# A graph kernel's first gather by tiles of edges instead of by visits

### What is the reference?

```python
h = jnp.maximum(_layernorm(x, axis=-1), 0.0)
# layer 0
seg_sum = segment_sum(h[src], dst); counts = segment_sum(1, dst)
h_neigh = seg_sum / jnp.maximum(counts, 1.0)[:, None]
x = x + concatenate((h, h_neigh), axis=1) @ W_left + b_left + h @ W_right
# layer 1: attention over the same edges
h = jnp.maximum(_layernorm(x, axis=-1), 0.0)
hn = normalised(h @ W.T + b) * 1.5 * sigmoid(h @ mag_w.T + mag_b)
scores = hn[src] @ a_s + hn[dst] @ a_t          # softmax over each receiver
agg = segment_sum(hn[src] * attn[:, None], dst)
x = x + clipped(expmap0(hn + agg))
```

### What does the change do?

The first gather fetches each tile once, in groups of 16 tiles (the first of 11), into a ring of 64 places. Visits stay in groups of 17. Setup computes, for each visit, its tile's place in the ring, and for each of the four slots the count of landings that the visits up to it need; and for each group of tiles the count of products after which all its places are free. TensorE loads the place of every visit into a register and, once a group, four landing counts; GpSimd loads one freeing count a group of tiles and waits for that many products. Setup also builds a table of the senders of tiles beside that of visits: two masked copies of the senders on VectorE, and products with one-hot matrices in the place of transposes. The second gather still goes by visits; its table of senders is stored later than before. The diff, cut to its core:

```diff
+            def tile_places():
+
+                for q in range(SLOTS):
+                    own.mark(nc.vector.tensor_scalar(vplace_i[:, q, :], vpos, float(1 + FRONT + PLACES - TG * q), None, ALU.add))
...
+                nc.vector.tensor_scalar(voff[:, 3:2 + SLOTS, :], vplace[:, 1:SLOTS, :], float(16 * TG), None, ALU.max)\
+                    .then_inc(s_to_pe, 1)
+            def tile_matches():
...
+                for tiles, match in ((tile_a, match_a), (tile_b, match_b)):
+                    for j in range(VC):
+                        nc.vector.tensor_scalar(match[:, j * P:(j + 1) * P], iota[:, :], tiles[:, j:j + 1], None, ALU.is_equal)\
+                            .then_inc(s_match, 1)
             def senders():
                 dve.wait_ge(s_vsrc, VC * 16)
-                nc.vector.tensor_copy(v_src, v_src_i).then_inc(s_to_pe, 1)
+                own.step(nc.vector.tensor_copy(v_src, v_src_i))
+                for j in range(VC):
+                    at = slice(j * P, (j + 1) * P)
+                    own.mark(nc.vector.scalar_tensor_tensor(v_own[:, at], iota[:, :], vfrom[:, j:j + 1], v_src[:, at],
+                                                            ALU.is_ge, ALU.mult))
+                own.wait()
+                for j in range(VC):
+                    at = slice(j * P, (j + 1) * P)
+                    nc.vector.scalar_tensor_tensor(v_own[:, at], iota[:, :], vto[:, j:j + 1], v_own[:, at],
+                                                   ALU.is_lt, ALU.mult).then_inc(s_own, 1)
...
+        def tile_gathers(pool, table, width, s_idx, s_rows, s_done):
+
+            def group(k, first):
+                for i in range(first, TG):
+                    at = (k * TG + i) * RW
+                    pool.indirect_dma_start(ring[:, at:at + width], None, table,
+                                            bass.IndirectOffsetOnAxis(idx_st[k][:, i:i + 1], 0)).then_inc(s_rows[k], 16)
+
+            def turn(r, k, g):
+                pool.wait_ge(s_idx[k], r * 16 + 16)
+                freed = pool.value_load(freed_at[0:1, bass.ds(g - SLOTS, 1)], min_val=1, max_val=VISITS)
+                pool.wait_ge(s_blocks, 2)
+                pool.wait_ge(s_done, freed)
+                group(k, 0)
+
+            for k in range(SLOTS):
+                pool.wait_ge(s_idx[k], 16)
+                group(k, FRONT if k == 0 else 0)
+            with pool.Fori(1, FULL) as r:
+                for k in range(SLOTS):
+                    turn(r, k, r * SLOTS + k)
+            for g in range(FULL * SLOTS, GROUPS):
+                turn(FULL, g - FULL * SLOTS, g)
...
+        def tile_place(eng, k, i):
+            return nc.s_assert_within(eng.value_load(off_st[k][0:1, 1, i:i + 1]), 0, (PLACES - 1) * RW,
+                                      skip_runtime_bounds_check_because="setup counts places 0 to PLACES - 1")
...
             def group(r, k, g):
                 n = visits_of(g)
                 a, b = rank(r, k, LAG), rank(r, k, LAG + 1)
-                pe.wait_ge(s_rows0[k], r * (GV * 16) + n * 16)
...
+                    landed = [pe.value_load(need_st[k][0:1, q:q + 1], min_val=FIRST_LANDED, max_val=16 * TG * (FULL + 1))
+                              for q in range(SLOTS)]
+                    at = tile_place(pe, k, 0)
+                    for q in range(SLOTS):
+                        pe.wait_ge(s_rows0[q], landed[q])
                 for i in range(n):
+                    if i > 0:
+                        at = tile_place(pe, k, i)
...
                     pe.wait_ge(s_hot0, g * GV + (i + 1))
                     pe.wait_ge(s_acc0, g * GV + (i + 1))
-                    nc.tensor.matmul(psum[VB[(k + i) % VIS]][:, 0:ACW], hot_of(k, i),
-                                     rows[:, k, i * RW:i * RW + ACW], start=True, stop=True).then_inc(s_prod0, 1)
+                    nc.tensor.matmul(psum[VB[(k + i) % VIS]][:, 0:ACW], hot_of(k, i), ring[:, bass.ds(at, ACW)],
+                                     start=True, stop=True).then_inc(s_prod0, 1)
...
-                gathers(pool, table0, D, s_free0, s_idx0, s_rows0)
+                tile_gathers(pool, table0, D, s_idx0, s_rows0, s_prod0)
```

More of the change, by code:

```diff
@@ L26, in build_program @@
     GROUPS = BLOCKS
+    TG = 16
+    FRONT = GROUPS * TG - TILES
     LAST_VISITS = VISITS - (GROUPS - 1) * GV
@@ L30, in build_program @@
     SLOTS = 4
+    PLACES = SLOTS * TG
+    FIRST_LANDED = 16 * (TG - FRONT)
     LAG = 2
@@ L36, in build_program @@
     NO_NODE = 20000
+    assert 0 <= FRONT < TG and PLACES == 64
+    assert all(GV * (g + 1) - 1 + FRONT < TG * (g + 2) for g in range(SLOTS - 1))
     assert D == 2 * P and BLOCKS <= P and 0 < LAST_VISITS <= GV and LAST_VISITS >= 11
@@ L62, in build_program @@
     visit_src = dram("visit_src", (P, VP), i32)
+    tile_src = dram("tile_src", (P, VP + TG), i32)
     visit_loc = dram("visit_loc", (P, VP))
-    visit_off = dram("visit_off", (1, VP), i32)
+    visit_off = dram("visit_off", (2 + SLOTS, VP), i32)
     visit_run = dram("visit_run", (4, VP))
@@ L120, in build_program @@
         cols = in_acc(32)
-        vk = in_acc(VC * 3).rearrange("p (j c) -> p j c", c=3)
+        NQ = 5
+        vk = in_acc(VC * NQ).rearrange("p (j c) -> p j c", c=NQ)
         vpos = in_acc(VC)
@@ L129, in build_program @@
         prev = in_acc(2 * VC).rearrange("p (q j) -> p q j", q=2)
-        voff = in_acc(VC)
+        voff = in_acc((2 + SLOTS) * VC).rearrange("p (q j) -> p q j", j=VC)
+        vplace = in_acc(SLOTS * VC).rearrange("p (q j) -> p q j", j=VC)
+        vplace_i = in_acc(SLOTS * VC, i32).rearrange("p (q j) -> p q j", j=VC)
+        vrest = in_acc(SLOTS * VC).rearrange("p (q j) -> p q j", j=VC)
+        vrest_i = in_acc(SLOTS * VC, i32).rearrange("p (q j) -> p q j", j=VC)
+        vtile = in_acc(VC)
+        vfrom = in_acc(VC)
+        vto = in_acc(VC)
+        tile_a = in_acc(VC)
+        tile_b = in_acc(VC)
+        upto = in_acc(BLOCKS)
+        upto_lim = in_acc(BLOCKS)
+        upto_row = in_acc(BLOCKS)
+        v_own = in_acc(VP)
+        t_idx_i = in_acc(VP, i32)
+        match_a = in_acc(VP)
+        match_b = in_acc(VP)
+        iota_i = in_acc(P, i32)
         voff_i = in_acc(P, i32)
@@ L161, in build_program @@
         recv = sb("recv", [P, BLOCKS])
-        last_edge = sb("last_edge", [P, BLOCKS], i32)
         number = sb("number", [P, BLOCKS])
         shift_edge = sb("shift_edge", [P, BLOCKS])
+        last_edge = shift_edge[:, :].bitcast(i32)
+        freed_at = sb("freed_at", [1, BLOCKS], i32)
         block_of = sb("block_of", [1, BLOCKS], i32)
@@ L218, in build_program @@
         loc_st = [sb(f"loc_st{k}", [P, GV]) for k in range(SLOTS)]
-        off_st = [sb(f"off_st{k}", [1, GV], i32) for k in range(SLOTS)]
+        off_st = [sb(f"off_st{k}", [1, 2, GV], i32) for k in range(SLOTS)]
+        need_st = [sb(f"need_st{k}", [1, SLOTS], i32) for k in range(SLOTS)]
         node_st = [sb(f"node_st{k}", [P, 2, GV]) for k in range(SLOTS)]
@@ L259, in build_program @@
         s_idx = sem("s_idx")
+        s_match = sem("s_match")
+        s_own = sem("s_own")
+        s_idx2 = sem("s_idx2")
         s_loc = sem("s_loc")
@@ L279, in build_program @@
         s_from_pe = sem("s_from_pe")
-        TO_PE = {"rows ahead": 1, "block ends": 2, "ranks": 3, "visit steps": 4, "acc offsets": 5, "senders": 6,
-                 "receivers": 7, "visits ahead": 8, "runs": 9}
+        TO_PE = {"rows ahead": 1, "block ends": 2, "ranks": 3, "visit steps": 4, "acc offsets": 5, "receivers": 6,
+                 "visits ahead": 7, "runs": 8}
         FROM_PE = {"rows ahead": 1, "block sizes": 2, "order": 3, "visits": 4, "weights": 6, "acc offsets": 7, "senders": 8,
-                   "receivers": 12, "visits ahead": 16, "runs": 17}
+                   "receivers": 12, "visits ahead": 16, "runs": 17, "visit senders": 18}
         s_free0 = [sem(f"s_free0{k}") for k in range(SLOTS)]
         TABS0 = 3
+        TABS1 = 3
+        METAS0 = 3
         def chunk_of(table, c):
@@ L341, in sp_setup @@
             sp.wait_ge(s_idx, len(QUADS))
[L342 removed]
+            sp.dma_start(tile_src[:, FRONT:FRONT + VP], t_idx_i).then_inc(s_tabs0, 16)
             sp.wait_ge(s_loc, len(QUADS))
@@ L411, in pe_setup @@
                              start=True, stop=True)
-            nc.tensor.matmul(psum[3][0:BLOCKS, 2:4], ranked_d[0:BLOCKS, :], cols[0:BLOCKS, 9:11], start=True, stop=True)
+            nc.tensor.matmul(psum[3][0:BLOCKS, 2:5], ranked_d[0:BLOCKS, :], cols[0:BLOCKS, 9:12], start=True, stop=True)
+            nc.tensor.matmul(psum[3][0:BLOCKS, 5:6], ranked[0:BLOCKS, 1:BLOCKS + 1], cols[0:BLOCKS, 3:4],
+                             start=True, stop=True)
             nc.tensor.matmul(psum[4][0:1, 0:BLOCKS], pidx[0:BLOCKS, :], ranked[0:BLOCKS, 1:BLOCKS + 1],
@@ L417, in pe_setup @@
             pe.wait_ge(s_to_pe, TO_PE["visit steps"])
+            nc.tensor.matmul(psum[7][0:1, 0:BLOCKS], ones[0:BLOCKS, 0:1], upto[0:BLOCKS, :], start=True, stop=True)
```

(142 more changed lines are left out.)

21 lines of the change are left out of this document (11 added, 10 removed).

### What does the profiler show before the change?

One profiled execution on the slowest core, in us unless ns is written; L12 is line 12 of the kernel. 1 busy time (PEld: TensorE's weight loads), 2 busy tenths in 40 slices (PEclk: granted clock), 3 DMA queues, 4 the chain that ended last, 5 costly groups with the idle time before them and its releaser, 6 DMA issues. The chain is left out here.

```text
span 4518.2 us, 68464 instructions
## 1 busy us (share of the span) xinstructions
PE 2953.7 (65%) x9580; PEld 2008.9 (44%) x9580; DVE 2534.9 (56%) x8850; ACT 1818.8 (40%) x5295; POOL 3283.8 (73%) x3457
## 2 busy tenths in 40 slices
PE   1467766776776677677647677667777767767740
PEld 1255555555555555555434444444444444444420
DVE  6566666666666666666535445444445444444558
ACT  4111111111111111111246656656656666666656
POOL 3677777777777777777477777777777777777755
PEclk8677777777777777777767777877777787777775
DMA  7544444444444444444344444444444444444449
GB/s 255 148 132 131 129 130 133 129 129 134 130 128 132 131 129 130 133 129 129 90 109 109 109 109 109 109 109 109 109 109 109 109 109 109 109 109 110 109 113 270
DMA packets 355096, 571.32 MB, mean 126 GB/s; under 512 B 150159, under 2 KB 244230, under 8 KB 354754
## 3 DMA queue, kind: packets, MB, share of 16 engines
q0 software_dynamic: 163392, 438.99, 36.3%
q1 hardware_dynamic: 128610, 63.26, 5.5%
q10 hardware_dynamic: 62784, 66.45, 4.3%
HBM read 512.65 MB, written 57.36 MB: 126 GB/s over the span
## 5 line engine op out<-in xcount | busy, mean ns | idle before, releaser
L763 POOL DMA_INDIRECT ring<-table,idx_st x3320 | 3149.3, 949 | 1116.4 <-issue 1116.4
L1248 PE MATMUL bank<-ring,onehot 128*128 128x257 f32 x3320 | 1303.5, 529 | 197.7 <-ACT onehot L1304 197.3
L1412 DVE SCALAR_TENSOR_TENSOR acc<-acc,fcol,bank 128x257 f32 x1660 | 800.0, 482 | 560.3 <-PE bank L1248 454.2
L1052 DVE TENSOR_TENSOR acc<-acc,bank 128x257 f32 x1660 | 700.6, 422 | 675.3 <-PE bank L963 576.4
L1304 ACT ACTIVATE onehot<-work,wcol,nwcol 128x128 f32<-128x128 f32 x1660 | 801.9, 483 | 544.4 <-DVE acc L1412 522.4
L963 PE MATMUL bank<-ring,onehot 128*128 128x257 f32 x1760 | 670.1, 514 | 494.7 <-DMA ring<-table,idx_st 352.6
L1248 PEld LDWEIGHTS bank<-ring,onehot 128*128 128x128 f32 x3320 | 755.0, 254 | 528.3 <-ACT onehot L1304 340.5
L963 PEld LDWEIGHTS bank<-ring,onehot 128*128 128x128 f32 x1760 | 410.9, 253 | 665.2 <-issue 566.1
L963 PE MATMUL bank<-ring,extra 128*128 128x257 f32 x1560 | 530.1, 455 | 188.9 <-DVE acc L1052 188.9
L1297 ACT ACTIVATE work<-iota,loc_st 128x128 f32<-128x128 f32 x1660 | 634.3, 388 | 15.0 <-ACT nwcol L1288 0.2
L963 PEld LDWEIGHTS bank<-ring,extra 128*128 128x128 f32 x1560 | 320.6, 224 | 312.2 <-issue 275.4
(11 more groups left out here) (249 smaller groups left out, 2484.9 us busy)
## 6 DMA issues: line engine op xcount, KB each, us to landing
ring<-table,idx_st POOLq DMA_INDIRECT x3320, 2.8
table<-work ACTq DMA_DIRECT2D x98, 129.0 KB, 2.9
ring<-in_x SPq DMA_DIRECT2D x14, 896.0 KB, 6.8
table<-ring ACTq DMA_DIRECT2D x14, 896.0 KB, 5.1
mid<-work ACTq DMA_DIRECT2D x98, 128.0 KB, 3.4
ring<-table SPq DMA_DIRECT2D x14, 896.0 KB
ring<-mid SPq DMA_DIRECT2D x14, 896.0 KB, 7.4
work<-table ACTq DMA_DIRECT2D x97, 128.0 KB
```

Source lines behind the costliest of these rows:

```text
L763: pool.indirect_dma_start(rows[:, k, i * RW:i * RW + width], None, table, bass.IndirectOffsetOnAxis(idx_st[k][:, i:i + 1], 0)).then_inc(s_ ...
L1052: nc.vector.tensor_tensor(at, at, psum[VB[(k + i) % VIS]][:, 0:ACW], ALU.add).then_inc(s_acc0, 1)
L1248: nc.tensor.matmul(psum[VB[(k + i) % VIS]][:, 0:ACW], onehot[(k + i) % 4][:, :], rows[:, k, i * RW:i * RW + ACW], start=True, stop=True).t ...
L1412: nc.vector.scalar_tensor_tensor(at, at, fcol[u][:, i:i + 1], psum[VB[(k + i) % VIS]][:, 0:ACW], ALU.mult, ALU.add).then_inc(s_acc1, 1)
```

### How fast was the old version?

| what | value |
| --- | --- |
| time, median of 3 (lowest to highest) | 4515.7 us (4515.4 to 4517.6) |
| profiled execution: its own time, its span | 4520.05 us, 4518.2 us |
| busy share: POOL (GpSimd), PE (TensorE), DVE (VectorE), ACT (ScalarE) | 73%, 65%, 56%, 40% |
| first indirect gather, last one | 125.2 us, 4333.0 us |
| 1000 to 2100 us (first gather): indirect gathers, POOL busy, PE busy, DVE busy | 877, 833 us, 774 us, 689 us |
| 1000 to 2000 us: TensorE's wait for landing rows | 160.5 us, 45 times |

### What did the forecast say?

The prediction took GpSimd to set the first gather's pace: 121 us gained, less 15 (count loads), 10 (setup) and 6 (small blocks), gives 90 us, so 4426 us, 8 times in 10 between 4395 and 4490 us.

### What happened to the run time?

The kernel needs nearly the same time, 0.49% more.

The changed kernel takes 4538.8 us (median of 5 runs, 4533.8 to 4543.7) against 4515.7 us before: a ratio of 1.0049 with a 95% interval of 1.0038 to 1.0060, so 23 us slower. Its profiled execution has a span of 4541.9 us.

What follows compares the result with a forecast made beforehand.

Steps and rivals of the forecast that it cites:

- the consumers cap the gain among the small blocks: First gather, small blocks: GpSimd needs under 19 us a group there, so TensorE and VectorE may limit the gain; 6 us cost.
- GpSimd sets the pace, and 97 gathers fewer are 121 us: First gather: GpSimd starts a gather every 1.25 us, so dropping 97 of 1660 gains 121 us.
- The consumers need 17.7 us a group, and most of TensorE's loads should hide: First gather: TensorE and VectorE beat GpSimd's 21.3 us; place loads, 5.2 us a group if bare, mostly hide behind running work.
- The wait that was taken for slack: First gather, group change: TensorE waits 3.57 us for its group's landing, so consumers need only about 17.7 us.
- GpSimd's own load of a count, 15 us: First gather: one count load a group on GpSimd, 98 of them 30 us if unhidden; half put down, 15 us cost.
- Setup, 10 us: Before the first gather: some 60 more VectorE operations, 15 to 20 us of work, partly hidden by waits; 10 us cost.
- The other side, TensorE's loads bare for every visit, 22.9 us a group: First gather rival: bare loads make TensorE set the pace, ending at about 4670 us; chance of slower by over 0.2% 0.14.

### Why was the prediction wrong?

**The main cause.** TensorE loads four landing counts and a place, one after the other, before the first product of every group: 3.6 us of register work, of which only as much hides as there are products still queued. In the changed kernel TensorE stood 2.0 to 3.2 us idle there, with its rows landed, and the load for every visit kept it from making that up. With the same four counts loaded in the middle of the group before, for three groups of four, the kernel took 4425.1 us in place of 4538.8 us. That one edit gives back a gain of the size expected, so the place of these loads is what it was lost to. The granted clock was higher in that run too (0.87 in place of 0.77 over 400 to 2000 us); how much of the gain is idle time and how much is clock was not separated.

**That this run lands on the forecast's 4426 us is in part luck.** Against the kernel before, its first gather was 124 us shorter (forecast 121) and began 17.7 us later (forecast 10); GpSimd's load of a count cost nothing (forecast 15); and the last add came 33.9 us behind the last gather in place of 19.1 us, 14.8 us that no term had. Nor did the consumers cap the gain among the small blocks, for which 6 us were put down: GpSimd waited for nothing. The errors cancel.

**GpSimd sets the pace, and 97 gathers fewer are 121 us: right as long as it does.** With the counts loaded ahead its first gather took 1957.9 us against 2082.0 us before, 124 us less. In the changed kernel the pace went over to TensorE and VectorE, and the stage between VectorE's first and last add stayed at 2068.1 us (2072.2 us before). GpSimd waited 102 us for free places there.

**The consumers need 17.7 us a group, and most of TensorE's loads should hide: this step failed.** The figure itself was good: with the counts out of the way, groups took 17.5 us, and the loads for every visit cost about 0.5 us a group when nothing else stops TensorE (17.4 and 17.5 us with them, 16.9 and 17.1 us without). Two things were left out of it.
- The loads at the head of a group. The prediction counted one load a visit and none of the four counts, though the diff shows them; and they hide only behind products still queued, 1.45 us of 3.6 us at the head that was read. Groups went to 19.5 to 20.0 us, about the 17.5 us and the idle time at the head. The head and the loads for every visit work together: with the latter left out (and sums that are not the reference's), too, GpSimd's pace was reached (1958.1 us for the stage).
- VectorE's restart. Once in four groups the first operation of the loop's new turn stood 6.1 us behind the last of the old one, and that group took 26.5 us. Before, the same idle time was 3.2 us (one packet of instructions in it, and now two) and lay within the time in which all waited for GpSimd. One turn of four groups is 19.5 + 19.6 + 20.0 + 26.5 = 85.6 us, 21.4 us a group: no less than the 21.3 us of GpSimd before. With half as many restarts the changed kernel took 4493.2 us, 46 us less.

**The wait that was taken for slack.** TensorE's 3.57 us before a group were taken as room for new work. That was right for one group by itself; the room of a whole turn is smaller by the restart, and the new loads stood exactly in that wait.

**GpSimd's own load of a count, 15 us: too much.** It took 290 ns, 94 times, and the distance between gathers stayed 0.30 us: nothing.

**Setup, 10 us: too little.** The first gather began 16.4 us later and the first add 29.8 us later, as the last tables went to memory 19 us later and the clearing of the sums took 6 us more. With GpSimd as pace-setter its own later start would count; with the consumers as pace-setters all 30 us did, and they turned an equal time into a slower one: 29.8 - 4.1 - 2.0 = 23.7 us.

**The other side, TensorE's loads bare for every visit, 22.9 us a group.** It named the right engine and the wrong loads: 21.1 us a group over the whole stage (2068.1 / 98).

### What carries over to other kernels?

When work is taken off the engine that sets the pace, the gain ends where the next engines stand; take their time over a whole turn of the loop, restart included, and not from one group. Register loads between products can hide behind running work, but loads that stand before the waits that open a group are bare as soon as the queued products run out: load the counts of the next group in the middle of this one. A wait put down to a transfer may be the sequencer's own work: see whether the wait instruction starts late, or right behind the work before it.

### What did the runs show of the hardware?

A register load from a tile in SBUF took 0.29 to 0.30 us on TensorE's, VectorE's and GpSimd's sequencers alike; where a load's bounds were checked, the next one began 0.65 us after it. VectorE's loop lost 6 us each time it began a new turn, and 5 us of stage for each restart taken away. The stop was two stands of 2.3 to 3.6 us, each with a packet of the instruction queue starting in it, and in the kernel before a single one of 2.2 to 3.1 us; why the changed loop needs two stays open. The Trainium skill, Runtime: NRT & Kernel Launch, section Instruction fetch mechanics, says that a taken branch to code outside the fetched window has to wait for its fetch. The trace agrees with that, by these packets in all 21 new turns of either kernel.

TensorE's granted clock over 400 to 2000 us was 0.75 in the kernel before, 0.77 in the changed one and 0.87 with the counts loaded ahead. Behind an idle time of 2.15 us at a head it fell from 1.00 to 0.50, and two visits took 1.74 us there in place of 1.03 us; behind 0.39 us it stayed at 1.00.
